# A transformer layer on eight cores: the output projection as three rounded products, bias rows spread one by one, new orders

## The chip, the cores and the metric

The kernel runs on the 8 cores of one Trainium2 chip. Each core computes 8 of the 64 graphs by itself, with a copy of all weights. A run's time is that of the slowest core, in microseconds (us). The cores form two dies (cores 0 to 3 and 4 to 7).

## The reference, cut to what matters

For each graph of 128 nodes with 256 channels, 8 heads of 32 channels and a hidden width of 1024, all in fp32:

```python
nx = layernorm(x, ln1_g, ln1_b)
q, k, v = nx @ Wq + bq, nx @ Wk + bk, nx @ Wv + bv
scores = einsum('bqhd,bkhd->bhqk', q, k) / sqrt(32)
scores = where(adj_mask[:, None], scores, -1e9)
out = einsum('bhqk,bkhd->bqhd', softmax(scores), v)
x = x + out @ Wo + bo
nx = layernorm(x, ln2_g, ln2_b)
x = x + gelu(nx @ W1 + b1) @ W2 + b2
```

## The kernel before, in words

**Tiling.** The 8 graphs of a core are handled in 4 pairs, i = 0 to 3; two graphs are 256 columns. The softmax goes graph by graph, g = 0 to 7, in halves of 4 heads, k = 0 and 1. All weights stay in SBUF. There are 8 PSUM banks, each handed from use to use by semaphores.

**Rounded products.** Most products are made of three: each operand is split into a rounded part (hi, type fp32r) and the rest (lo = value - hi), and hi x hi, lo x hi and hi x lo are summed in a bank. split_product writes the three; project_upper and project_lower, up and down have them in other orders. The output projection (out_projection, L1009), the scores, the weighted values and the transposes are plain fp32 instead.

**A pair's way.** Statistics (pair_stats, variances on VectorE), inv_std on POOL, pair_norm on VectorE (nx), transposed on TensorE, transposed_out on ScalarE, upper_half on VectorE and lower_half on POOL give nt_hi and nt_lo. Then keys, queries and values on TensorE, their copies with biases (values_out adds the bias row bv), scores, scores_out on VectorE (mask and the row's extreme), exps on ScalarE, reciprocals on VectorE, normalise on POOL (L315), weights_transposed on TensorE, weights_out on ScalarE and VectorE, weighted_values on TensorE, heads_out on ScalarE (L468, bank 1 to SBUF), out_projection back into bank 1, residual on VectorE. POOL has added bo to x beforehand (add_out_bias). Then the second norm (stats_2, variances_2, inv_std2, norm_2, transposed_2, n2_out, split_2) and the MLP: up, gelu twice on ScalarE (once rounded, once not), split_h on VectorE, down, outputs. add_mlp_bias on POOL adds b2 to x before outputs. For pairs 0 and 1 the sums of up are copied out of the bank first (up_out).

**The start.** TensorE runs dummy products on the identity, WARM[0] times ahead of x, WARM[1] ahead of the first transposes, WARM[2] behind the bias rows; each dummy product is two instructions. The bias rows bv, bo, b2 are spread over all partitions by spread_biases, with a single row of ones as weights (L890, L892), and copied out by bias_rows_out (L412, L414). The weights of q, k, v are rounded by ScalarE (weights_hi, L418); their rests are made by VectorE (weights_lo, L674) and POOL (L303). The weights of the MLP are rounded by VectorE (mlp_upper, L680) and their rests made by POOL (mlp_lower, L329), eight chunks each.

**What sets the order.** Each engine has one list of calls, written out by hand, and works it off strictly in order. A call first waits for its semaphores; while it waits, all behind it on that engine waits too. The input DMAs are all issued at the start, on SyncE's queue and two on ScalarE's.

## Time and profile before

| | us |
|---|---|
| median of 3 runs | 106.95 |
| lowest and highest run | 106.59, 108.95 |
| the profiled execution, its own time | 106.55 |
| its span on the slowest core (core 5) | 104.8 |
| spans of all cores | 103.5 to 104.8 |
| busy: TensorE, VectorE, ScalarE, POOL | 99.2, 76.3, 74.7, 53.4 |

The span goes from the first to the last instruction of a core; the run's time also holds what lies around it. Busy times of TensorE come from modelled ends and overlap from one instruction to the next, so the distance between two starts says more than a duration. PE is TensorE, PEld its weight loads, DVE VectorE, ACT ScalarE, SP SyncE.

### The profile page before, as it was taken

The page shows a single profiled execution, that of the slowest core. Times are in us where ns is not written, and L with a number is a line of the kernel's source. Part 1 is how long each engine was busy: PE and PEld are TensorE (multiplying, and loading weights), DVE is VectorE, ACT ScalarE, POOL GpSimd, SP SyncE. Part 2 cuts the span into 40 slices and gives each one's busy share as a digit, 9 for nine tenths or more (in the row PEclk, how much of TensorE's full clock was granted, in tenths as well). Part 3 has the DMA queues.
Part 4 walks back from the last instruction along what each step waited for, and adds up shares of the span by engine and source line. Part 5 has one row for each costly group of instructions (what it writes and reads, how often), then busy time and mean ns, then how long its engine had stood idle before and what let it go on. Part 6 is the DMA issues. An engine that isn't in the chain of part 4 may idle for free.

```text
span 104.8 us, 2790 instructions; the slowest of 8 cores (103.5 to 104.8 us)
## 1 busy us (share of the span) xinstructions
PE 99.2 (95%) x942; PEld 93.7 (89%) x942; DVE 76.3 (73%) x287; ACT 74.7 (71%) x243; POOL 53.4 (51%) x66
## 2 busy tenths in 40 slices
PE   4989999799999999999999999999999999999990
PEld 4947989798988999899899997999999999999990
DVE  0378469989999989999899897998455865302551
ACT  3337449999999997994599935919899859307900
POOL 3125369969969999939784969396200000000000
PEclk9995799999999999999999999999999999999999
DMA  2699998000000000000000000000000202000023
GB/s 56 203 236 270 287 321 283 11 3 0 0 6 0 0 6 3 0 0 9 0 3 0 0 0 6 0 6 0 3 0 0 100 22 85 0 0 0 0 87 119
DMA packets 5060, 5.57 MB, mean 53 GB/s; under 512 B 563, under 2 KB 4790, under 8 KB 5046
## 3 DMA queue, kind: packets, MB, share of 16 engines
q1 hardware_dynamic: 4630, 5.00, 15.8%
q10 hardware_dynamic: 416, 0.39, 1.1%
q8 instruction: 8, 0.13, 0.5%
q14 instruction: 6, 0.05, 0.2%
HBM read 4.34 MB, written 1.05 MB: 51 GB/s over the span
## 4 chain that ended last, share of the span: by engine, by line
PE 75%; POOL 10%; ACT 4%; DMA 3%; DVE 2%; issue 2%; POOLq 0%; DVEq 0%
PE bank L1070 22%; PE bank L1051 22%; PE bank L1009 7%; PE bank L986 6%; PE bank L916 4%; POOL pw L315 3%; PE bank L880 3%; DMA xs<-in_x 3%; POOL nt_lo L298 2%; PE bank L972 2%; POOL rstd L290 2%; PE bank L999 2%; PE bank L1023 2%; ACT nt_sb L425 2%; PE bank L922 2%
## 5 line engine op out<-in xcount | busy, mean ns | idle before, releaser
L456 ACT ACTIVATE pw<-pw,min_z 128x128 f32<-128x128 f32 x64 | 24.9, 398 | 2.7 <-DVE min_z L650 2.7
L721 DVE TENSOR_TENSOR h_lo<-h_sb,h_hi 128x256 fp32r<-128x256 f32 x32 | 15.1, 479 | 12.9 <-ACT h_sb L493 12.9
L315 POOL TENSOR_TENSOR pw<-pw,rinv 128x512 f32<-128x512 f32 x16 | 16.7, 1049 | 4.3 <-DVE rinv L658 4.0
L1070 PE MATMUL bank<-mlp_hi,h_hi 128*128 128x256 f32 x64 | 18.4, 288 | 0.2 <-ACT n_sb L475 0.2
L1051 PE MATMUL bank<-n_hi,mlp_hi 128*128 128x256 f32 x64 | 18.6, 291 | 0.0
L1051 PE MATMUL bank<-n_lo,mlp_hi 128*128 128x256 f32 x64 | 18.1, 283 | 0.0
L1070 PE MATMUL bank<-mlp_lo,h_hi 128*128 128x256 f32 x64 | 18.1, 283 | 0.0
L1051 PE MATMUL bank<-n_hi,mlp_lo 128*128 128x256 f32 x64 | 18.1, 283 | 0.0
L1070 PE MATMUL bank<-mlp_hi,h_lo 128*128 128x256 f32 x64 | 18.1, 283 | 0.0
L650 DVE CUSTOM_DVE_ANT_0 pw<-bank,mask_add 128x128 f32<-128x128 f32 x64 | 14.4, 282 | 0.0
L1070 PEld LDWEIGHTS bank<-mlp_hi,h_hi 128*128 128x128 f32 x64 | 12.3, 192 | 0.5 <-DVE h_lo L721 0.4
L456 ACT ACTIVATION_READ_ACCUMULATOR pw<-pw,min_z 128x1 f32 x64 | 12.6, 196 | 0.0
L1051 PEld LDWEIGHTS bank<-n_hi,mlp_hi 128*128 128x128 f32 x64 | 12.3, 192 | 0.1
L1070 PEld LDWEIGHTS bank<-mlp_lo,h_hi 128*128 128x128 f32 x64 | 12.3, 192 | 0.0
L1051 PEld LDWEIGHTS bank<-n_hi,mlp_lo 128*128 128x128 f32 x64 | 12.3, 192 | 0.0
L1070 PEld LDWEIGHTS bank<-mlp_hi,h_lo 128*128 128x128 f32 x64 | 12.3, 192 | 0.0
L1051 PEld LDWEIGHTS bank<-n_lo,mlp_hi 128*128 128x128 f32 x64 | 12.3, 192 | 0.0
L329 POOL TENSOR_TENSOR mlp_lo<-mlp_raw,mlp_hi 128x512 fp32r<-128x512 f32 x8 | 10.7, 1348 | 2.7 <-DVE mlp_hi L680 2.7
L489 ACT ACTIVATE h_hi<-bank,cols 128x256 fp32r<-128x256 f32 x16 | 7.7, 483 | 5.0 <-PE bank L1051 4.9
L986 PE MATMUL bank<-ident,pw 128*128 128x128 f32 x64 | 9.8, 276 | 0.8 <-POOL pw L315 0.6
L916 PE MATMUL bank<-nt_hi,wqkv_hi 128*128 128x256 f32 x32 | 9.5, 318 | 0.0
L493 ACT ACTIVATE h_sb<-bank,cols 128x256 f32<-128x256 f32 x16 | 7.8, 485 | 1.7 <-DVE h_lo L721 1.7
(88 smaller groups left out, 238.4 us busy)
## 6 DMA issues: line engine op xcount, KB each, us to landing
mlp_raw<-in_w SPq DMA_DIRECT2D x2, 1024.0 KB, 10.3
xs<-in_x SPq DMA_DIRECT2D x3, 256.0 KB, 6.6
out<-xs SPq DMA_DIRECT2D x3, 256.0 KB, 2.2
qkv_raw<-in_wk ACTq DMA_DIRECT2D x1, 256.0 KB, 3.7
qkv_raw<-in_wq SPq DMA_DIRECT2D x1, 256.0 KB, 5.2
qkv_raw<-in_wv SPq DMA_DIRECT2D x1, 256.0 KB, 5.3
wo_sb<-in_wo SPq DMA_DIRECT2D x1, 256.0 KB, 7.3
out<-xs SPq DMA_DIRECT2D x2, 128.0 KB, 1.7
```

The source lines that it names most:

```text
L315: nc.gpsimd.tensor_tensor(pw[:, u, hs, :], pw[:, u, hs, :], rinv[:, u, hs].unsqueeze(2).to_broadcast([P, HPT, S]), ALU.mult).then_inc(p_do ...
L329: nc.gpsimd.tensor_tensor(mlp_lo[:, n, part], mlp_raw[:, n, part], mlp_hi[:, n, part].bitcast(FP32), ALU.subtract)\
L456: nc.scalar.activation(pw[:, u, h, :], pw[:, u, h, :], ACT.Exp, bias=min_z[:, u, h:h + 1], scale=-1.0, accum_out=sums[:, u, h:h + 1]).then ...
L489: nc.scalar.activation(h_hi[:, n % HB, :], sums_of, ACT.Gelu, bias=b1_cols[:, f:f + 1]).then_inc(h_hi_done, 1)
L493: nc.scalar.activation(h_sb[:, n % 2, :], sums_of, ACT.Gelu, bias=b1_cols[:, f:f + 1]).then_inc(gelu_done, 1)
L650: nc.vector.tensor_tensor_reduce(out=pw[:, u, h, :], in0=s_ps[j][:, g % 2, k, :], in1=mask_add[:, g, :], scale=-SCALE, scalar=3e38, op0=AL ...
L721: nc.vector.tensor_tensor(h_lo[:, n % HB, :], h_sb[:, n % 2, :], h_hi[:, n % HB, :].bitcast(FP32), ALU.subtract).then_inc(h_lo_done, 1)
L916: nc.tensor.matmul(dst, w[:, n, k, m * P:(m + 1) * P], nt_hi[:, i % 2, k, :], start=(k == 0 and w is wqkv_hi), stop=False)
L986: mm = nc.tensor.transpose(pt_ps[:, h, :], pw[:, g % NB, HPT * k + h, :], ident[:, :])
L1009: mm = nc.tensor.matmul(wo_ps[:, b, :], oT[:, b, k, :], wo_sb[:, k, :], start=(k == 0), stop=(k == KT - 1))
L1051: mm = nc.tensor.matmul(up_ps(i, f), a[:, k, outs], b[:, i % 2, k, :], start=(n == 0), stop=(n == len(terms) - 1))
L1070: mm = nc.tensor.matmul(y_ps(i, j), a[:, n % HB, toks], b[:, f, :], start=(f == 0 and u == 0), stop=(f == FT - 1 and u == 2))
```

## The change

- The output projection becomes three rounded products per block. heads_out writes the rounded part oT_hi; VectorE's new heads_lower subtracts it from the same bank and writes oT_lo, and only then out_projection may start. wo is rounded by ScalarE (out_weights_hi) and its rest made by POOL (out_weights_lo), once.
- Each bias row has its own semaphore, its own product (spread_bias) and its own copy. The first is spread ahead of the first transposes, the other two between the upper and the lower products of K; ScalarE copies the first ahead of weights_hi(K).
- The dummies: 10 products ahead of x as before, 4 behind the first transposes, none elsewhere.
- The lists of calls of POOL, ScalarE, VectorE and TensorE have new orders. No DMA is moved; the three of the bias rows signal separately.

In the diff, declarations of semaphores, the raised counts of rows_done and the last orders of VectorE (outputs(i) some calls sooner) are left out.

```diff
--- before.py
+++ after.py
@@ -37,7 +37,7 @@
...
     NB = 2
-    WARM = (10, 1, 2)
+    WARM = (10, 4, 0)
     assert S == P and H == 2 * P and HPT == 4 and FT == 8 and PAIRS == 4
@@ -95,7 +95,10 @@
...
         pT = sb("pT", [P, 2, HEADS, S])
-        oT = sb("oT", [P, 2, KT, S])
+        oT_hi = sb("oT_hi", [P, 2, KT, S], F32R)
+        oT_lo = sb("oT_lo", [P, 2, KT, S], F32R)
+        wo_hi = sb("wo_hi", [P, KT, H], F32R)
+        wo_lo = sb("wo_lo", [P, KT, H], F32R)
 
@@ -145,6 +148,9 @@
...
 
+        def rows_ps(n):
+            return bank[2 + n % 2][:, 0:H]
+
         def t2_ps(i):
@@ -167,7 +173,7 @@
...
         cols_in = sem("cols_in")
-        bias_in = sem("bias_in")
+        bias_in = [sem("bv_in"), sem("bo_in"), sem("b2_in")]
         ones_done = sem("ones_done")
@@ -247,7 +256,7 @@
...
             for n, row in enumerate((bv, bo, b2)):
-                sp.dma_start(bias_one[:, n, :], row.partition_broadcast(1)).then_inc(bias_in, 16)
+                sp.dma_start(bias_one[:, n, :], row.partition_broadcast(1)).then_inc(bias_in[n], 16)
             load_wide(qkv_raw[:, Q, :, :], wq, qkv_in[Q])
@@ -316,8 +325,13 @@
...
 
+            def out_weights_lo():
+                pool.wait_ge(wo_hi_done, 1)
+                nc.gpsimd.tensor_tensor(wo_lo[:, :, :], wo_sb[:, :, :], wo_hi[:, :, :].bitcast(FP32),
+                                        ALU.subtract).then_inc(wo_lo_done, 1)
+
             def add_out_bias(i):
-                pool.wait_ge(rows_done, 1)
+                pool.wait_ge(rows_done, 2)
                 pool.wait_ge(nx_done, 2 * i + 2)
@@ -363,39 +377,40 @@
...
             normalise(1, 1)
+            out_weights_lo()
             inv_std(3)
+            normalise(2, 0)
+            masks(3)
             mlp_lower(0)
-            normalise(2, 0)
-            mlp_lower(1)
             normalise(2, 1)
-            mlp_lower(2)
             lower_half(3)
             normalise(3, 0)
+            mlp_lower(1)
             normalise(3, 1)
+            mlp_lower(2)
+            inv_std2(0)
+            add_out_bias(1)
             normalise(4, 0)
-            inv_std2(0)
+            normalise(4, 1)
             mlp_lower(3)
-            normalise(4, 1)
-            masks(3)
-            add_out_bias(1)
             normalise(5, 0)
...
             add_out_bias(2)
-            add_mlp_bias(0)
             inv_std2(1)
...
             normalise(6, 1)
+            mlp_lower(4)
+            normalise(7, 0)
+            normalise(7, 1)
+            mlp_lower(5)
+            inv_std2(2)
+            add_out_bias(3)
+            mlp_lower(6)
+            inv_std2(3)
+            mlp_lower(7)
+            add_mlp_bias(0)
             add_mlp_bias(1)
-            normalise(7, 0)
-            add_out_bias(3)
-            normalise(7, 1)
-            inv_std2(2)
             add_mlp_bias(2)
-            mlp_lower(4)
-            mlp_lower(5)
-            mlp_lower(6)
-            mlp_lower(7)
-            inv_std2(3)
             add_mlp_bias(3)
@@ -408,10 +423,7 @@
...
                 act.wait_ge(rows_mm, n + 1)
-                if n == 0:
-                    nc.scalar.activation(bias_rows[:, 0:2, :], halves_of(2), ACT.Copy).then_inc(rows_done, 1)
-                else:
-                    nc.scalar.activation(bias_rows[:, 2, :], bank[3][:, 0:H], ACT.Copy).then_inc(rows_done, 1)
+                nc.scalar.activation(bias_rows[:, n, :], rows_ps(n), ACT.Copy).then_inc(rows_done, 1)
 
@@ -465,7 +477,13 @@
...
                 act.wait_ge(pv_mm, i + 1)
-                nc.scalar.activation(oT[:, :, :, :], o_ps, ACT.Copy).then_inc(o_out, 1)
+                if i > 0:
+                    act.wait_ge(wo_mm, i)
+                nc.scalar.activation(oT_hi[:, :, :, :], o_ps, ACT.Copy).then_inc(o_hi_done, 1)
+
+            def out_weights_hi():
+                act.wait_ge(wo_in, 16)
+                nc.scalar.activation(wo_hi[:, :, :], wo_sb[:, :, :], ACT.Copy).then_inc(wo_hi_done, 1)
 
@@ -493,15 +511,16 @@
...
 
+            bias_rows_out(0)
             weights_hi(K)
             first_upper()
+            first_transposed_out()
             weights_hi(Q)
-            bias_rows_out(0)
             bias_rows_out(1)
-            first_transposed_out()
+            bias_rows_out(2)
             keys_out(0, [0])
+            keys_out(0, [1])
             weights_hi(V)
-            keys_out(0, [1])
             transposed_out(1)
@@ -512,32 +531,33 @@
...
             exps(1, 4, 8)
+            out_weights_hi()
             weights_out(1)
...
             queries_out(2)
+            heads_out(0)
             exps(2, 7, 8)
+            exps(3, 0, 1)
+            transposed_out(3)
             weights_out(2)
-            transposed_out(3)
-            exps(3, 0, 1)
-            heads_out(0)
             exps(3, 1, 3)
...
             exps(4, 6, 8)
+            queries_out(3)
             exps(5, 0, 3)
-            queries_out(3)
             exps(5, 3, 4)
-            weights_out(4)
             exps(5, 4, 5)
             heads_out(1)
+            weights_out(4)
             n2_out(0)
             exps(5, 5, 8)
+            weights_out(5)
             exps(6, 0, 1)
             exps(6, 1, 2)
-            weights_out(5)
             exps(6, 2, 8)
@@ -545,20 +565,20 @@
...
             nc.scalar.activation(early[:, 1:2], ident[:, 0:1], ACT.Gelu)
+            weights_out(7)
             gelu(0, 0)
             gelu(0, 1)
-            weights_out(7)
-            n2_out(2)
             heads_out(3)
             gelu(0, 2)
+            n2_out(2)
             gelu(0, 3)
...
             gelu(1, 0)
+            gelu(1, 1)
             n2_out(3)
-            gelu(1, 1)
             gelu(1, 2)
@@ -663,6 +683,13 @@
...
 
+            def heads_lower(i):
+                dve.wait_ge(o_hi_done, i + 1)
+                if i > 0:
+                    dve.wait_ge(wo_mm, i)
+                nc.vector.tensor_tensor(oT_lo[:, :, :, :], o_ps, oT_hi[:, :, :, :].bitcast(FP32),
+                                        ALU.subtract).then_inc(o_out, 1)
+
             def residual(i):
@@ -735,25 +762,26 @@
...
             first_lower(0)
+            first_lower(1)
             pair_stats(1)
             variances(1)
-            first_lower(1)
             weights_lo(Q, 0)
...
             scores_out(0, 0)
+            scores_out(0, 1)
             pair_stats(2)
-            scores_out(0, 1)
             variances(2)
             reciprocals(0, 0)
+            scores_out(1, 0)
             values_out(0)
-            scores_out(1, 0)
             reciprocals(0, 1)
             pair_norm(2)
+            scores_out(1, 1)
             reciprocals(1, 0)
-            scores_out(1, 1)
+            mlp_upper(0)
             pair_stats(3)
@@ -761,102 +789,105 @@
...
             scores_out(2, 0)
-            mlp_upper(0)
             scores_out(2, 1)
+            mlp_upper(1)
+            reciprocals(2, 0)
             weights_out(1)
-            reciprocals(2, 0)
             scores_out(3, 0)
             pair_norm(3)
-            mlp_upper(1)
+            scores_out(3, 1)
+            reciprocals(2, 1)
+            heads_lower(0)
+            upper_half(3)
             mlp_upper(2)
-            reciprocals(2, 1)
-            scores_out(3, 1)
-            upper_half(3)
             values_out(2)
...
             scores_out(4, 0)
+            scores_out(4, 1)
             weights_out(2)
-            scores_out(4, 1)
             reciprocals(3, 1)
             residual(0)
-            reciprocals(4, 0)
             stats_2(0)
             stats_2(1)
+            reciprocals(4, 0)
             variances_2(0)
+            scores_out(5, 0)
             mlp_upper(3)
             weights_out(3)
+            mlp_upper(4)
             reciprocals(4, 1)
-            scores_out(5, 0)
             scores_out(5, 1)
             norm_2(0)
+            heads_lower(1)
+            scores_out(6, 0)
+            values_out(3)
+            split_2(0)
             reciprocals(5, 0)
-            values_out(3)
-            scores_out(6, 0)
+            reciprocals(5, 1)
             weights_out(4)
-            split_2(0)
-            reciprocals(5, 1)
             residual(1)
+            scores_out(6, 1)
             stats_2(2)
             stats_2(3)
+            up_out(0, 0)
             variances_2(1)
-            up_out(0, 0)
+            mlp_upper(5)
             weights_out(5)
-            scores_out(6, 1)
+            reciprocals(6, 0)
             up_out(0, 1)
-            reciprocals(6, 0)
             up_out(0, 2)
...
             reciprocals(6, 1)
-            mlp_upper(4)
             scores_out(7, 0)
             scores_out(7, 1)
+            heads_lower(2)
             up_out(0, 3)
...
             weights_out(6)
-            residual(2)
             reciprocals(7, 1)
             up_out(1, 0)
+            residual(2)
             stats_2(4)
...
             variances_2(2)
-            mlp_upper(5)
+            split_h(0, 0)
+            weights_out(7)
             up_out(1, 1)
-            split_h(0, 0)
+            up_out(1, 2)
             norm_2(2)
-            up_out(1, 2)
-            weights_out(7)
+            mlp_upper(6)
+            heads_lower(3)
             up_out(1, 3)
             split_h(0, 1)
+            split_h(0, 2)
             split_2(2)
-            split_h(0, 2)
-            mlp_upper(6)
-            mlp_upper(7)
             residual(3)
...
             stats_2(7)
+            split_h(0, 3)
             variances_2(3)
-            split_h(0, 3)
             split_h(0, 4)
             split_h(0, 5)
+            split_h(0, 6)
             norm_2(3)
-            split_h(0, 6)
+            mlp_upper(7)
             split_h(0, 7)
...
@@ -884,12 +915,12 @@
...
 
-            def spread_biases():
+            def spread_bias(n):
                 pe.wait_ge(ones_done, 1)
-                pe.wait_ge(bias_in, 48)
-                nc.tensor.matmul(bank[2][:, :], ones_one[:, :], bias_one[:, 0:2, :], start=True, stop=True)\
-                    .then_inc(rows_mm, 1)
-                nc.tensor.matmul(bank[3][:, 0:H], ones_one[:, :], bias_one[:, 2, :], start=True, stop=True)\
+                pe.wait_ge(bias_in[n], 16)
+                if n > 1:
+                    pe.wait_ge(rows_done, n - 1)
+                nc.tensor.matmul(rows_ps(n), ones_one[:, :], bias_one[:, n, :], start=True, stop=True)\
                     .then_inc(rows_mm, 1)
@@ -1002,12 +1033,11 @@
...
             def out_projection(i):
-                pe.wait_ge(wo_in, 16)
+                pe.wait_ge(wo_lo_done, 1)
                 pe.wait_ge(o_out, i + 1)
                 for b in range(2):
-                    for k in range(KT):
-                        mm = nc.tensor.matmul(wo_ps[:, b, :], oT[:, b, k, :], wo_sb[:, k, :],
-                                              start=(k == 0), stop=(k == KT - 1))
+                    mm = split_product(wo_ps[:, b, :], lambda k: oT_hi[:, b, k, :], lambda k: oT_lo[:, b, k, :],
+                                       lambda k: wo_hi[:, k, :], lambda k: wo_lo[:, k, :], range(KT))
                 mm.then_inc(wo_mm, 1)
@@ -1077,12 +1107,14 @@
...
             pe.wait_ge(x_in[0], 16)
+            spread_bias(0)
+            transposed(0)
             warm_up(WARM[1])
-            transposed(0)
-            spread_biases()
+            project_upper(K, k_ps(0, 0), 0, 0)
             warm_up(WARM[2])
-            project_upper(K, k_ps(0, 0), 0, 0)
             project_upper(K, k_ps(0, 1), 0, 1)
+            spread_bias(1)
+            spread_bias(2)
             project_lower(K, k_ps(0, 0), 0, 0)
@@ -1116,16 +1148,16 @@
...
             values(3)
-            weights_transposed(4, 0)
             weighted_values(1)
             scores(3)
+            weights_transposed(4, 0)
             transposed_2(0)
...
             out_projection(1)
+            up(0, 0)
             weights_transposed(5, 0)
-            up(0, 0)
+            up(0, 1)
             weights_transposed(5, 1)
-            up(0, 1)
             up(0, 2)
@@ -1134,15 +1166,15 @@
...
             up(1, 0)
+            weights_transposed(7, 0)
             up(1, 1)
-            weights_transposed(7, 0)
+            weights_transposed(7, 1)
             up(1, 2)
-            weights_transposed(7, 1)
+            weighted_values(3)
             up(1, 3)
             transposed_2(2)
-            weighted_values(3)
+            out_projection(3)
             down(0, 0)
-            out_projection(3)
             down(0, 1)
...
             up(2, 0)
```

## Rows read from the trace of the kernel before

**Rows 1.** The page: busy us (share) x instructions; granted clock in 40 slices, in tenths.

```profile
PE 99.2 (95%) x942; PEld 93.7 (89%) x942; DVE 76.3 (73%) x287; ACT 74.7 (71%) x243; POOL 53.4 (51%) x66
...
PEclk9995799999999999999999999999999999999999
```

**Rows 2.** Chain of waits, core 5: start us, us, engine and line, x instructions.

```profile
8.10 0.56 PE bank L892 x2
...
9.80 1.71 PE bank L916 x8
...
19.11 1.02 POOL pw L315
...
33.74 1.73 PE bank L1009 x8
...
36.89 0.44 PE bank L986 x4
...
39.20 1.44 PE bank L880 x12
...
44.21 1.86 PE bank L1009 x8
```

**Rows 3.** Windows, core 5: stretch and its us, busy us of each engine (x instructions).

```profile
20.00:30.00 10.00, 9.62 (x124) 8.78 (x125) 9.38 (x50) 9.80 (x40) 8.16 (x10) 1.00 0.01 2
30.00:48.00 18.00, 18.00 (x209) 16.70 (x208) 16.98 (x80) 17.20 (x71) 15.68 (x16) 1.00 0.01 2
48.00:66.00 18.00, 17.80 (x191) 16.75 (x190) 16.17 (x55) 12.34 (x41) 14.36 (x15) 1.00 0.01 2
```

**Rows 4.** The list of cores: span and mean granted clock.

```profile
core 0: 104.3 us, clock 1.000
...
core 5: 104.8 us, clock 0.984
core 6: 104.4 us, clock 1.000
```

**Rows 5.** Groups by line: shapes, count, busy us, mean ns, idle before.

```profile
L329 POOL TENSOR_TENSOR mlp_lo<-mlp_raw,mlp_hi 128x512 fp32r<-128x512 f32 x8 | 10.7, 1348 | 2.7 <-DVE mlp_hi L680 2.7
...
L670 DVE TENSOR_TENSOR xs<-bank,xs 128x512 f32<-128x512 f32 x4 | 2.7, 676 | 0.0
...
L418 ACT ACTIVATE wqkv_hi<-qkv_raw 128x512 fp32r<-128x512 f32 x3 | 1.9, 629 | 2.1 <-DMA qkv_raw<-in_wk 1.7 <-DMA qkv_raw<-in_wq 0.4
...
L414 ACT ACTIVATE bias_rows<-bank 128x256 f32<-128x256 f32 x1 | 0.4, 377 | 0.0
```

**Rows 6.** Timeline of VectorE, core 5, near 46 us: start us, us, instruction.

```profile
45.36 0.69 DVE L707 TENSOR_TENSOR n_lo<-n_sb,n_hi 128x512 fp32r<-128x512 f32 x1
```

**Rows 7.** Timeline of the start, core 5; idle before and releaser in brackets.

```profile
5.82 0.73 DVE L605 TENSOR_SCALAR nx<-xs,mv,rstd 128x256 f32<-128x256 f32 x2 [1.17 <-POOL rstd L290]
...
6.28 0.76 PE L906 MATMUL bank<-ident,nx 128*128 128x128 f32 x4 [0.47 <-DVE nx L605]
...
7.16 0.55 DVE L618 TENSOR_SCALAR nt_hi<-bank,cols 128x256 fp32r<-128x256 f32 x1
...
9.45 0.56 PE L916 MATMUL bank<-nt_hi,wqkv_hi 128*128 128x256 f32 x1
...
11.27 0.74 DVE L605 TENSOR_SCALAR nx<-xs,mv,rstd 128x256 f32<-128x256 f32 x2 [0.60 <-POOL rstd L290]
...
13.39 0.60 PE L906 MATMUL bank<-ident,nx 128*128 128x128 f32 x4
```

**Rows 8.** Timeline of the start, core 0, from 4 us on.

```profile
3.60 2.98 PE L885 MATMUL bank<-ident 128*128 128x128 f32 x13
...
6.11 0.63 ACT L418 ACTIVATE wqkv_hi<-qkv_raw 128x512 fp32r<-128x512 f32 x1 [2.96 <-DMA qkv_raw<-in_wk]
...
11.62 0.74 DVE L605 TENSOR_SCALAR nx<-xs,mv,rstd 128x256 f32<-128x256 f32 x2 [0.60 <-POOL rstd L290]
...
12.64 0.60 PE L906 MATMUL bank<-ident,nx 128*128 128x128 f32 x4
```

17 lines of the change are left out of this document (10 added, 7 removed).

## The prediction

> **What bounds the kernel now.** I read first the page's shares: TensorE is busy for 99.2 of 104.8 us, and its clock line falls in two of the forty slices, between 8 and 13 us [rows 1]. Then the chain of waits [rows 2]: up to about 20 us it changes engine all the time, POOL's scaling at 19.11 being a late step of it, for which TensorE's transposes wait. From 29.5 us on it is TensorE almost alone, instruction behind instruction, to the last addition. So what TensorE saves after 29.5 us is saved at the end, if VectorE, ScalarE and POOL can hand things over as much sooner. The windows by stage say how doubtful that is [rows 3]: from 20 to 66 us VectorE is busy for 9.38 of 10, 16.98 of 18 and 16.17 of 18 us, idle for 3.5 us in all. It is the second bound. The list of cores says which core sets the time [rows 4]: core 5 with 104.8 us at a mean clock of 0.984, against 104.4 for the slowest core at full clock. I ask of each edit what it does to TensorE's sum, to VectorE's, and to the first 13 us on either kind of core.
>
> **1. The output projection, on TensorE.** Before, one projection is 4 plain fp32 products, each run as 2 instructions: 8 in 1.73 us, one of the four 1.86 (the other two are again 1.73) [rows 2]. Together 7.05 us, 0.216 an instruction. After, one is 12 rounded products of 128x128 by 128x256, the form that values() has already: 12 in 1.44 us [rows 2], 0.12 each. Four are 5.76 us. Saved: 1.29 us, 0.29 to 0.42 each.
> The row thus shows 0.43 us for a plain product and 0.36 for three rounded ones. A rule weighed against it: the Trainium skill (FP8 and Floating Point Precision, section TensorE Precision Notes) says that true fp32 takes four passes through the array. Four at the rounded product's 0.12 would be 0.48 a product, and the saving by that rule 1.9 us; the row's 0.43 speaks against it, and the sum goes by the row.
>
> **2. The new work beside it.** VectorE gets four subtractions out of a bank with a second operand in SBUF. The nearest row is the residual, of the same size and kinds: 676 ns [rows 5]; 4 x 0.68 = 2.7 us, three of them before 60 us. ScalarE's heads_out keeps its duration, and ScalarE gets one rounding of wo, by the copies of the q, k, v weights 0.63 us [rows 5], hidden beside the exponentials. POOL gets the rest of wo; mlp_lower has its kinds and its size: 1.35 us [rows 5]. It stands where mlp_lower(0) stood, which moves back, so the next scaling isn't late; from 60 us POOL is idle anyway.
> The projection now waits for ScalarE's copy and then the subtraction, 1.3 us behind the last weighted_values. Between those two TensorE has 1.9 us or more of other work in each of the four places (for the fourth it is up(1,3), 12 products at 0.12, and four transposes, 0.44 [rows 2]), so the chain itself is covered. What is not covered is what queues behind the subtraction on VectorE: the scores' masking, values_out and split_2, for which TensorE waits.
> I walked the queues through 25 to 60 us with the durations of before. At the second projection TensorE is 0.7 us ahead (0.29 + 0.42). It now goes straight to up(0,0), as weights_transposed(5,0), 0.44 us, has been moved behind it. up(0,0) needs split_2(0), whose subtraction ended at 46.05 before [rows 6]. The new order puts heads_lower(1), scores_out(6,0) and values_out(3) ahead of it, and the second transposes come only 0.5 us sooner: I get 45.6 us for its end, and TensorE there at 45.1. So it idles 0.5 us, and is ahead by 0.3 rather than 0.7. The same happens mildly at the second transposes of pair 1 and at up(1,0) (0.3 us each), where VectorE carries heads_lower(2) too: about 0.1 us ahead is left. Behind 57 us VectorE has room; the third projection's 0.29 is partly in that, the fourth's 0.29 comes whole, and down(0,0) no longer waits for ScalarE's n2_out, as the projection now stands ahead of it. Net of parts 1 and 2: -0.7 us. Bounds: -1.3 (nothing taken back) and +1.7 (all of the three subtractions, 3 x 0.67, on the path, and only the last projection's 0.3 saved).
>
> **3. The start.** Before, TensorE spreads all bias rows behind the first transposes, and K's product begins at 9.45 us though the last of what it reads ended at 7.71 [rows 7]. After, bias 0 comes before the transposes, eight dummy instructions behind them, biases 1 and 2 (two instructions each, 0.28 us apiece [rows 2], so about 1.0 us) between K's upper and lower products, where TensorE would wait for the rests anyway. That by itself is a gain. But ScalarE's queue now starts with the copy of bias row 0, and weights_hi(K) stands behind it. It waits for TensorE's dummies.
> On core 0 the dummies run at the low clock: 13 instructions in 2.98 us [rows 8], some 0.21 each, where four transposes of the same size take 0.44 at the high one [rows 2]. Twenty of them end at about 5.9 us, bias 0 with twice the columns at about 6.75, the copy (377 ns [rows 5]) at 7.3, weights_hi(K) at 7.9, where it had started at 6.11 [rows 8]: 1.1 us late. Behind it on VectorE come weights_lo(K), the first halves and rests, and only then the statistics of pair 1, with both first_lower ahead of them now. Its nx goes from 11.62 to about 12.75, and the transposes of pair 1 end at about 13.8 instead of 13.24: +0.55 us. From there the lateness goes through to the end, as the cores of before show: core 5 transposes pair 1 at 13.39, core 0 at 12.64 [rows 7, 8], 0.75 apart, and their spans are 0.5 apart [rows 4].
> On core 5 the dummies reached the high clock sooner, and VectorE was held by nx of pair 0 until 6.55 in any case: nx of pair 1 comes at about 11.9 instead of 11.27 [rows 7], but the transposes had waited till 13.39 behind products at the low clock (8 in 1.71 us, 0.21 each instead of 0.12 [rows 2]). Without that dip they come at 12.3: -1.0 us.
>
> **4. Orders.** masks(3), mlp_upper and mlp_lower are moved into other gaps. mlp_upper(7) now comes behind norm_2(3), and mlp_lower(7) behind it, which I put 0.6 us ahead of down(0,6): no cost; if that cover goes, TensorE stands there for as long. add_mlp_bias lands after POOL's other work, some 8 us before outputs(0) reads it: nothing. No DMA is moved.
>
> **The sum.** Core 6, the slowest at full clock, had 104.4: + 0.5 - 0.7 = 104.2 us. Core 5 gets 104.8 - 1.0 - 0.7 = 103.1 and no longer counts. The slowest goes from 104.8 to 104.2, -0.6. The profiled execution took 106.55 us, 1.75 more than its span; it lies 0.4 under the median of the runs shown (106.95) and by their lowest (106.59). 106.55 - 0.6 = 105.95; as one of the three runs was a good deal above the others, I take 105.9.
>
> **The rivals.**
> A. All comes through. VectorE's 3.5 us of idle time between 20 and 66 us hold the three subtractions, and the start costs nothing, as weights_hi(K) was early on most cores. Then 104.4 - 1.3 + 0 = 103.1 us of span, 104.85 in time, to 104.3 if the wait for POOL at 20 us goes too. For it: POOL waited for rinv and VectorE for TensorE in several places, so there is some play. Against it: the idle time is not where the subtractions stand.
> B. Slower: VectorE becomes the bound from 25 to 57 us. The place is split_2(0) and norm_2(1); the price is three subtractions of 0.67 less the last projection's 0.3, +1.7, and the start's +0.5: 104.4 + 2.2 = 106.6 us of span, 108.35 in time; with a core at the low clock again 109.1. It decides from the point where VectorE reaches split_2(0) later than before: 46.05 plus the start's shift. Against it: masking and mlp_upper have been moved forward into gaps.
> C. The clock. On core 5 TensorE stood for 0.47 us ahead of the first transposes [rows 7] and then ran bias products that read one row, and after these came the low level, 1.2 GHz, for K's product: 0.21 us an instruction [rows 2]. After the change it stands too: for K's halves at about 8.5, for Q's rests at about 11.2. If one core falls to the low level there, that core is 0.75 us later (the 13.39 against 12.64 above): 105.95 + 0.7 = 106.6. The Trainium skill (TensorE: Matmul & The Clock Gate, section What's actually happening) calls the throttled state the default, which activity releases: by that rule the four dummies behind the transposes help and the new waits harm; the trace agrees so far that two of eight cores fell after such a stretch.
>
> **Numbers.** Forecast 0.45, A 0.26, B 0.17, C 0.12. Predicted 105.9 us. The forecast's own range is 105.3 to 106.5. For 8 in 10 I take in C, most of A and the lesser half of B: 104.4 to 107.4. A measurement of this kernel tells about 2% from no change, 2.1 us: faster than 104.8 is a good half of A, 0.14; slower than 109.1 needs B with the clock or a worse one, 0.07; within 2% 0.79.
>
> **What would show it.** Right: the projection 12 instructions in 1.44 us; heads_lower near 0.68; weights_hi(K) starting after 6.3 us on every core; the transposes of pair 1 ending at 13.5 to 14 on cores like 0; gaps of 0.3 to 0.5 us on TensorE ahead of up(0,0) and the second transposes of pair 1. Wrong: no gap there (A), or gaps of over 0.6 ahead of each of them (B); heads_lower near 1 us; K's product starting no sooner than 9.4 on core 5; low clock between 8 and 13 us (C).

## The result, and the profile after

The changed kernel takes 107.69 us (median of 4 runs, 107.51 to 107.80), the kernel before, on the same chip, 106.89 us (median of 4, 106.59 to 108.95). The ratio is 1.0089, with an interval of 1.0063 to 1.0114: about 0.9% slower. The prediction was 105.9 us with a range of 104.4 to 107.4, a little faster; the time lies outside the range and on the other side of the kernel before. (Here and below, ratios leave out the runs in which one die was disturbed or that lie over 1.5% above the fastest of their kernel, which leaves two runs of e1 and too few of e14.)

The profiled execution took 107.51 us, with a span of 105.7, so 1.8 us lie around it, as before. Its page, slowest core 1: busy us (share) x instructions, and the granted clock in 40 slices:

```profile
PE 99.2 (94%) x962; PEld 93.6 (89%) x962; DVE 78.8 (75%) x291; ACT 75.5 (71%) x245; POOL 55.7 (53%) x67
...
PEclk9999999999999999999999999999999999999999
```

Beside [rows 1]: VectorE has 2.5 us more, as costed, and the clock falls nowhere. TensorE's busy time stays at 99.2 us though the projection is shorter; it holds modelled ends, so what the projection saves is read below from distances. The list of cores says that no one core is to blame: the fastest of the eight is at 104.9 us, above the slowest of before [rows 4].

```profile
core 0: 104.9 us, clock 1.000
core 1: 105.7 us, clock 0.999
...
core 5: 104.9 us, clock 1.000
core 6: 105.7 us, clock 0.999
core 7: 105.2 us, clock 1.000
```

Over the eight cores the mean span goes from 104.26 to 105.35 us. The chain of waits of core 1 (start us, us, engine and line) shows where: in the first 21 us.

```profile
1.52 4.62 PE bank L916 x20
6.15 0.87 PE bank L923 x2
...
7.43 0.53 ACT wqkv_hi L430
...
20.26 1.02 POOL pw L324
21.32 0.66 PE bank L1017 x4
...
31.87 1.43 PE bank L911 x12
...
40.16 1.63 PE bank L911 x12
...
44.53 0.61 ACT pT L476
45.27 0.63 PE bank L1017 x4
45.90 1.43 PE bank L911 x12
47.32 1.68 PE bank L1081 x12
...
56.69 1.58 PE bank L911 x12
58.27 1.61 PE bank L1081 x12
...
64.63 1.63 PE bank L1081 x12
...
66.69 1.43 PE bank L911 x12
```

L916 are the dummies, L923 the bias row, L430 weights_hi(K), L324 the scaling of sample 0. The first weights_transposed (L1017) starts at 21.32 us. On the same core before:

```profile
19.30 0.66 PE L986 MATMUL bank<-ident,pw 128*128 128x128 f32 x4 [0.56 <-POOL pw L315]
```

That is 2.0 us later, where I had 0.55 for the start. The four projections (L911 at 31.87, 45.90, 56.69 and 66.69) take 5.87 us instead of 7.05. And VectorE's and POOL's timelines of core 1 at the start (us, us, line; idle before in brackets) hold what I had not seen:

```profile
12.98 1.68 DVE L625 TENSOR_SCALAR nx<-xs,mv,rstd 128x256 f32<-128x256 f32 x2 [1.35 <-POOL rstd L299]
```

```profile
13.25 1.26 POOL L312 TENSOR_TENSOR wqkv_lo<-qkv_raw,wqkv_hi 128x512 fp32r<-128x512 f32 x1 [0.30 <-ACT wqkv_hi L430]
```

The normalisation of pair 1 took 0.74 us before on every core [rows 7, 8]. Now it takes 1.68 us on six of eight, since POOL computes V's rests at the same time, and TensorE's second two transposes wait 0.77 us for it. The other two, cores 2 and 3, begin it at 13.28 us, when POOL isn't yet at V's rests, and it takes 0.74.

### The profile page after: what moved, and what is told of

It reads as the page before. It is cut to its first block, busy times and chain, and to the rows that moved or that the text cites. A ratio compares the mean times of both kernels' runs of the same rounds, so it can differ in the third digit from the quotient of the medians.

```text
span 105.7 us, 2845 instructions; the slowest of 8 cores (104.9 to 105.7 us)
## 1 busy us (share of the span) xinstructions
PE 99.2 (94%) x962; PEld 93.6 (89%) x962; DVE 78.8 (75%) x291; ACT 75.5 (71%) x245; POOL 55.7 (53%) x67
## 4 chain that ended last, share of the span: by engine, by line
PE 82%; POOL 7%; ACT 4%; issue 4%; DVE 1%; POOLq 0%
PE bank L1081 22%; PE bank L1100 22%; PE bank L911 10%; PE bank L1017 8%; PE bank L916 4%; PE bank L1030 4%; PE bank L947 4%; PE bank L1003 3%; PE bank L953 2%; ACT wqkv_hi L430 1%; PE bank L1053 1%; POOL nt_lo L307 1%; POOL xs L336 1%; POOL rstd L299 1%; ACT nt_sb L437 1%
## 5 line engine op out<-in xcount | busy, mean ns | idle before, releaser
L748 DVE TENSOR_TENSOR h_lo<-h_sb,h_hi 128x256 fp32r<-128x256 f32 x32 | 16.0, 516 | 10.5 <-ACT h_sb L511 10.4
L324 POOL TENSOR_TENSOR pw<-pw,rinv 128x512 f32<-128x512 f32 x16 | 16.8, 1054 | 4.7 <-DVE rinv L678 4.6
L468 ACT ACTIVATION_READ_ACCUMULATOR pw<-pw,min_z 128x1 f32 x64 | 14.0, 219 | 0.0
L1017 PE MATMUL bank<-ident,pw 128*128 128x128 f32 x64 | 10.0, 278 | 0.9 <-POOL pw L324 0.4
L947 PE MATMUL bank<-nt_hi,wqkv_hi 128*128 128x256 f32 x32 | 8.8, 297 | 0.3 <-DVE wqkv_lo L701 0.3
L1017 PEld LDWEIGHTS bank<-ident,pw 128*128 128x128 f32 x64 | 7.0, 140 | 2.1 <-issue 1.0
```

Of the source, the lines that this page charges most:

```text
L324: nc.gpsimd.tensor_tensor(pw[:, u, hs, :], pw[:, u, hs, :], rinv[:, u, hs].unsqueeze(2).to_broadcast([P, HPT, S]), ALU.mult).then_inc(p_do ...
L468: nc.scalar.activation(pw[:, u, h, :], pw[:, u, h, :], ACT.Exp, bias=min_z[:, u, h:h + 1], scale=-1.0, accum_out=sums[:, u, h:h + 1]).then ...
L748: nc.vector.tensor_tensor(h_lo[:, n % HB, :], h_sb[:, n % 2, :], h_hi[:, n % HB, :].bitcast(FP32), ALU.subtract).then_inc(h_lo_done, 1)
L947: nc.tensor.matmul(dst, w[:, n, k, m * P:(m + 1) * P], nt_hi[:, i % 2, k, :], start=(k == 0 and w is wqkv_hi), stop=False)
L1017: mm = nc.tensor.transpose(pt_ps[:, h, :], pw[:, g % NB, HPT * k + h, :], ident[:, :])
```

## The experiments

**Theory S**, made from this comparison: the changed start costs more than the whole gain, in three parts: (a) weights_hi(K) stands behind the copy of bias row 0; (b) pair 1's normalisation meets POOL's rests of V; (c) on some cores TensorE comes up to its high pace late (theory C in the expectations; its rival there, W, is chance or the number of dummies). **Rival M**: the middle (subtractions, new orders) is what is slower; for the subtractions the expectations call it theory V. "Like cores" are the single spans of cores with a clock over 0.99, in the runs compared; the kernel before has 103.9 us there, and 104.9 on the 47 spans of 216 whose mean clock is lower, at 0.98; beside all the runs it is 146 of 560. In e1 and e3 the two numbers are those of two kinds of cores. The last two columns cut the one profiled execution of each kernel in two on each core, at the start of its first weights_transposed: "start" is that time, "rest" is from there to the end of the last product, both as means of the eight cores.

| run | built from | us | ratio to before [95%] | like cores, mean | start | rest |
|---|---|---|---|---|---|---|
| before | | 106.73 to 106.97 | 1 | 103.9 | 19.45 | 81.97 |
| changed | | 107.69 | 1.0089 [1.0063, 1.0114] | 105.4 | 20.91 | 81.82 |
| e7 | before + start | 107.79 | 1.0116 [1.0081, 1.0151] | 105.6 | 20.68 | 82.03 |
| e4 | changed, old start | 106.33 | 0.9942 [0.9910, 0.9974] | 103.6 | 19.84 | 81.77 |
| e1 | changed, copy late | 107.38 | 0.9904, of 2 runs only | 103.4 or 105.5 | 19.51 | 81.76 |
| e2 | changed, V's rests late | 107.21 | 1.0030 [0.9994, 1.0066] | 104.6 | 19.93 | 81.75 |
| e3 | both | 107.39 | 1.0082 [1.0052, 1.0112] | 103.4 or 105.5 | 19.40 | 81.76 |
| e5 | e1, bias rows in the middle | 107.35 | 1.0073 [1.0042, 1.0105] | 104.0 | 19.99 | 81.77 |
| e6 | e1, 2 dummies more | 106.29 | 0.9973 [0.9955, 0.9991] | 103.9 | 19.68 | 81.78 |
| e10 | e3, 2 dummies more | 106.39 | 0.9966 [0.9931, 1.0002] | 104.0 | 19.58 | 81.76 |
| e11 | e10, 2 dummies fewer behind | 106.32 | 0.9984 [0.9962, 1.0006] | 103.9 | 19.38 | 81.76 |
| e12 | e4, 2 dummies more | 106.19 | 0.9946 [0.9917, 0.9975] | 103.8 | 19.24 | 81.77 |
| e8 | before + rounded projection | 111.59 | 1.0469 [1.0368, 1.0570] | 108.0 | 19.25 | 86.10 |
| e9 | e4, plain projection | 109.33 | 1.0236 [1.0154, 1.0319] | 105.6 | 19.41 | 83.77 |
| e13 | e12, scaling waits | 106.50 | 0.9983 [0.9963, 1.0004] | 104.1 | 19.16 | 82.05 |
| e14 | e9, scaling waits | 113.60 | none | 104.9 | 20.11 | 83.01 |
| e15 | e8, two moved | 110.01 | 1.0276 [1.0233, 1.0320] | 106.6 | 19.15 | 84.83 |

Within one run the rest differs by 0.16 us at most from core to core, so it tells kernels apart that the times don't. (For e8 it is the mean of seven cores: on core 7 it is 87.60, as the clock falls there at 68 to 72 us, to 0.67 in the mean of that stretch, around TensorE's stand of 1.7 us.)

### The start alone, and all but the start

e7 puts the changed start (bias rows one by one, dummies, the copies' and halves' order) into the kernel before:

```diff
-    WARM = (10, 1, 2)
+    WARM = (10, 4, 0)
...
+            bias_rows_out(0)
             weights_hi(K)
             first_upper()
+            first_transposed_out()
             weights_hi(Q)
-            bias_rows_out(0)
             bias_rows_out(1)
+            bias_rows_out(2)
```

> The kernel before with nothing but the changed start: bias row 0 ahead of the transposes, dummies 10, 4, 0, the other two between K's products, ScalarE's copy of row 0 at its head, first_lower(1) ahead of the statistics. Theory S: slower than the kernel before by what the changed kernel loses and a bit more, as the rounded projection and the later orders are absent: 107.9 to 108.2, ratio 1.011 to 1.014. Theory V: 106.9, as before.

e4 takes the same lines back in the changed kernel, all else kept.

> The changed kernel with the whole start of the kernel before: bias rows spread together behind the first transposes, dummies 10, 1, 2, ScalarE's and VectorE's old order up to keys_out(0). What is left of the change is the rounded projection and the orders behind the start. Theory S: the rest of the change is worth -0.3 to -0.7 us, so 106.3 to 106.6 against 106.9 for the kernel before. Theory V: 107.4 or more, as the subtractions are still there.

Measured: the start alone +1.2% (107.79 us, a little under the time expected and inside the ratio), all the rest -0.6%, as expected. The two make 1.0057, the whole change 1.0089, which is the same within the intervals. Rival M falls as the cause of the loss: the rest is a gain, of 0.3 us on like cores. The two columns of the profiled executions say the same more sharply: the changed kernel reaches the first weights_transposed 1.46 us later on the mean core and then needs 0.15 us less, and e4, with the old start, 0.20 less, shorter on every core; e7's rest is that of before within 0.06.

### The parts of the start

e1, the copy behind the weights' copies; e2, V's rests behind the normalisation; e3, both:

```diff
-            bias_rows_out(0)
             weights_hi(K)
             first_upper()
             first_transposed_out()
             weights_hi(Q)
+            bias_rows_out(0)
...
             inv_std(1)
+            pool.wait_ge(nx_done, 4)
             weights_lo(V, slice(0, 2))
```

> The changed kernel (107.69 us; ratio 1.009), with ScalarE's copy of bias row 0 moved from the head of its list to behind weights_hi(Q). Theory S (the start costs the time, by the weights of K waiting for the bias row, and nx of pair 1 then colliding with POOL's rest of V's weights): weights_hi(K) starts when its DMA has landed, 4.4 to 6.1 us, the statistics of pair 1 some 0.7 us sooner, and the first scaled transposes (weights_transposed(0,0)) at 19.8 to 20.5 instead of 20.4 to 21.3; 106.9 us, or 106.2 if the collision goes with it. Theory V (VectorE's four subtractions are what costs, the start is beside the point): no change, 107.6.

> The changed kernel with one wait more: POOL makes the rests of V's weights only when both nx of pair 1 are there. Theory S: the pair of nx takes 0.74 us on every core instead of 1.68 on six of eight, the transposes of pair 1 end some 0.8 us sooner on those, and the time falls by 0.5 to 0.8 to about 107.0. If POOL's later rest of V then holds up values(0), half of it comes back. Theory V: no change, 107.6. If the 1.68 us has another cause than POOL, nx stays at 1.68.

> The two edits together. Theory S: 106.1 us, 1.5 less than the changed kernel, as the slowest core's first scaled transposes come at about 19.8. Theory V: 107.6.

e2 shows part (b) by itself. VectorE's timeline of its core 1, and POOL's:

```profile
12.39 0.74 DVE L626 TENSOR_SCALAR nx<-xs,mv,rstd 128x256 f32<-128x256 f32 x2 [1.35 <-POOL rstd L299]
```

```profile
13.27 1.27 POOL L312 TENSOR_TENSOR wqkv_lo<-qkv_raw,wqkv_hi 128x512 fp32r<-128x512 f32 x1 [0.91 <-DVE nx L626]
```

With POOL standing, the same two instructions take 0.74 us again, on all eight cores, and the mean span of all runs falls from 105.4 to 104.6. The time gains only 0.5 us (107.21, for about 107.0 expected), as 22 of 80 spans are still at 104.9 or more.

e1 did more than move a copy. The normalisation starts sooner (at 11.16 to 11.86 us on six cores) and takes 0.73 to 0.74 us on all eight: the collision with V's rests is gone without e3's wait, and e3 has the same spans as e1. So on these cores part (b) followed from part (a). Both times missed what was expected (106.9 or 106.2 for e1, 106.1 for e3), through part (c), which neither edit touches.

e1 splits the cores in two kinds: 62 of 80 spans at 103.9 or less, 16 at 104.9 or more. Its profile has one of each; TensorE's timeline of core 4 (span 105.6) and of core 6 (103.2), start us, us, line:

```profile
6.08 1.22 PE L923 MATMUL bank<-bias_one,ones_one 1*128 1x256 f32 x2
7.23 1.11 PE L937 MATMUL bank<-ident,nx 128*128 128x128 f32 x4
8.14 1.91 PE L916 MATMUL bank<-ident 128*128 128x128 f32 x8
9.70 0.56 PE L947 MATMUL bank<-nt_hi,wqkv_hi 128*128 128x256 f32 x1
```

```profile
5.73 0.69 PE L923 MATMUL bank<-bias_one,ones_one 1*128 1x256 f32 x2
6.37 0.76 PE L937 MATMUL bank<-ident,nx 128*128 128x128 f32 x4
6.97 1.06 PE L916 MATMUL bank<-ident 128*128 128x128 f32 x8
7.84 0.35 PE L947 MATMUL bank<-nt_hi,wqkv_hi 128*128 128x256 f32 x1
```

On core 4 the bias row takes 1.22 us instead of 0.69, eight dummies 1.91 instead of 1.06, and K's product starts 1.9 us later. The recorded granted clock is 1.00 in both cases, so that this is the lower of the two levels I read only from the durations, which are those of the recorded falls. This is part (c). The cores whose bias row ran at the slow pace to its end (1.22 us) stay slow until about 10 us: cores 2 and 3 of the changed kernel, 4 and 5 of e1, 4 of e3. Reaching it at the slow pace isn't enough: on core 1 of the changed kernel the dummies end just as late (6.15 us), but the bias row takes 0.93 and the transposes behind it are fast (0.66). As the time is that of the slowest of eight cores, one core in five is enough to show in nearly every run: in e1 and e3 most cores gain 2 us and the time 0.3.

e6 leaves bias row 0 where it is and starts with 12 dummies (two instructions each) instead of 10; e5 moves all three rows between K's upper and lower products, with 11.

```diff
-    WARM = (10, 4, 0)
+    WARM = (12, 4, 0)
```

> e1's kernel, bias row 0 still ahead of the first transposes, with 12 dummy products ahead of x instead of 10. Theory C: the one-row product comes 0.85 us later on a core at the low clock, which has mostly risen by then, so late cores get rare; the transposes come some 0.4 to 0.8 us later on cores at the low clock instead; 105.9 to 106.4 us. Rival W as chance alone: a late core in nearly each run, 107.3 or more.

> From e1: two kinds of core, 103.0 to 104.3 us of span and 105.3 to 105.7, the latter with all of the first 9.7 us at the low clock. This kernel is e1's with all three bias rows spread between K's upper and lower products, none ahead of the first transposes, and 11 dummy products ahead of x as long as before instead of 10. Theory C (the one-row bias product ahead of the transposes leaves TensorE too little worked when the clock is about to rise, and one core in five then stays low until 9.7 us): no core above 104.5, the slowest-of-eight about 103.8, time 105.5 us. Rival W (late cores come from the number of dummies or from chance alone, as before): some core at 105.4 in nearly each run, 107.3 us.

In e6 one core of 80 is at 104.9 or more, and that one by part (b): its normalisation takes 1.79 us. The time is 106.29, 1.4 us better than the changed kernel. So the late cores come from what stands ahead of the rise. Whether that is the one-row product or the number of dummies is not told apart: every kernel with late cores has the row and 10 dummies ahead of the first transposes, and those without have 12 and the row (e6, e10, e11) or at least 11 and no row (before, e4, e5, e12). e5 missed. It has no late core, but the recorded falls are back on 13 of 40, at 105.4 us each. Its core 2 by windows (stretch, busy us of each engine, granted clock, DMA):

```profile
10.00:11.00 1.00, 0.87 (x5) 0.56 (x5) 0.40 (x1) 0.54 (x2) 0.84 (x3) 1.00 1.07 280
11.00:12.00 1.00, 1.00 (x8) 1.00 (x8) 0.73 (x2) 0.95 (x3) 0.24 (x1) 0.75 0.98 332
12.00:13.00 1.00, 1.00 (x6) 1.00 (x6) 0.33 (x2) 0.64 (x2) 0.22 (x1) 0.50 1.07 334
```

It falls to 0.50, the level of 1.2 GHz, between 11 and 12 us, behind six instructions of one-row products (8.88 to 10.80 us). In one block the rows are often followed by a fall, before as in e5; in the kernels that spread them apart, hardly ever.

e10 has all three cures, e11 fewer dummies behind the first transposes, e12 the old start with two dummies more (each called a pair in the expectations, as it is two instructions):

> The changed kernel with all three cures of the start: the copy of bias row 0 behind the weights' copies on ScalarE, 12 pairs of dummies instead of 10, and POOL's rests of V behind the second normalisation of pair 1. The run with the first two had 106.29 and its slowest cores were those with a normalisation of 1.79 us (105.0). With the third cure no core has it: I expect spans of 103.1 to 104.6, a time of 106.0 to 106.3 and a ratio of 0.992 to 0.997. If the normalisation beside POOL is not the cause of the slow cores, nothing changes: cores of 105.0 remain, 106.3.

> The same with 2 pairs of dummies behind the first transposes instead of 4. If the start is bound by TensorE's own order there (12 + 4 pairs ahead of K's product), K's product begins 0.3 to 0.5 us sooner and the time is 0.2 to 0.4 us less, 105.7 to 106.0. If it is bound by what K's product reads (halves by VectorE), nothing moves: 106.0 to 106.3. If the four pairs keep the clock at its high level, falls come back on some cores: spans of 105 and a time of 107.

> The changed kernel with the whole old start, but 12 pairs of dummies ahead of the first transposes instead of 10. In the run with 10 pairs (106.33) the four cores whose dummies ended at 5.97 to 6.24 us fell to the low level at 8 to 13 us and had spans of 104.5 to 104.8, and the four whose dummies ended at 6.57 didn't fall and had 103.6 to 104.0. If the stand of TensorE ahead of the first transposes is what precedes the fall, two more pairs close it: no falls, spans of 103.4 to 104.2, 105.6 to 106.0 us, ratio 0.986 to 0.992. If the one-row bias products alone precede it, the falls stay: 106.3 to 106.6.

e10 and e11 gained nothing on e6 (106.39 and 106.32, just above what was expected), and e11's clock falls on no core, so two of the four dummies behind the transposes can go without a fall. In e6's profile only one core of eight had the stretched normalisation (1.79 us), so there was little to cure; in e10's profile the spans follow the end of the dummies instead (6.01 us on the core of 103.3, 7.00 on the two of 104.4 and the one of 104.6). e12 came true in its mechanism, with 1 fall in 80 instead of 20, and missed its time (105.6 to 106.0 expected), as the later end of the dummies takes 0.2 us of it back on like cores: 106.19 against 106.33. e4 and e12 are not told apart. Both are 0.5% faster than the kernel before and the best that I have.

### The middle

e8 puts only the rounded projection into the old orders, its new work in the gaps that looked nearest; e9 takes only the projection out of e4 (out_weights_hi, out_weights_lo and the four heads_lower go, and the plain products come back), and so leaves the new orders. Two of e8's six new calls:

```diff
             inv_std(3)
+            out_weights_lo()
             mlp_lower(0)
...
             split_2(2)
+            heads_lower(3)
```

> The kernel before with nothing but the rounded projection: rounding and rest of wo, heads_out in halves, one subtraction a pair put in near where the next values_out or split stands, all other orders and the start as before. If TensorE's saving of 1.2 us came through it would be 105.7; as VectorE has little room between 20 and 58 us and no order was adapted I expect half or more back: 106.2 to 107.2, ratio about 1.00. Theory V has it at 107.5 or more.

> The changed kernel with the old start and with the old plain projection: only the new orders of the engines are left of the change. Its partner is the run with the old start and the rounded projection, 106.33 us, like cores 103.59 us of span. If the orders carry the rest of the change and the projection's saving of 1.19 us on TensorE is eaten by the four subtractions on VectorE (my theory), the span of a core at full clock is 103.4 to 104.2 and the ratio to the kernel before 0.99 to 1.00. If the rounded projection is worth its full saving within these orders, the like cores are at 104.6 to 104.9, and the orders alone cost 0.7 to 1.0 us against the kernel before (103.9). If the subtractions cost more than the products save, they are below 103.4.

Both were far off. By the rest column the projection alone, placed like this, costs 4.1 us and the orders alone 1.8 us, and together they gain 0.2 (on like cores 4.1, 1.6 and 0.3). Neither part may be priced without the other. e8's waits of TensorE on core 1 (engine line <- releaser: us, times, longest):

```profile
PE bank L910 <- DVE oT_lo L689: 2.1, 2, 1.7
PE bank L1016 <- POOL pw L321: 2.0, 2, 1.4
```

The fourth subtraction stands on VectorE behind split_2(2) and holds the projection up for 1.7 us; the rest of wo and mlp_lower(0), two instructions of 1.3 us, stand on POOL ahead of a scaling that TensorE needs, 1.4 us. And VectorE's normalisations are stretched again. norm_2(0), the second normalisation of pair 0, by the timelines of VectorE on core 1, first in e4, then in e9:

```profile
40.08 1.53 DVE L726 TENSOR_SCALAR nx<-xs,mv,rstd 128x256 f32<-128x256 f32 x2
```

```profile
41.62 2.49 DVE L700 TENSOR_SCALAR nx<-xs,mv,rstd 128x256 f32<-128x256 f32 x2
```

In the kernel before norm_2(0) took 0.90 us on this core, and those of pairs 1 to 3 take 0.73 to 0.80 in all of them. In e9 two scalings of POOL (40.46 to 42.68) and mlp_lower (42.65) lie beside it. So I asked whether this stretching is the rest of the loss. e13 and e14 let POOL's scaling wait for it (sample 4's first in e12, its second in e9), e15 moves e8's two culprits:

```diff
+            pool.wait_ge(nx2_done, 1)
             normalise(4, 0)
```

> The changed kernel with the old start and 12 pairs of dummies (106.19 us, like cores 103.82) and one wait more: POOL begins the scaling of sample 4 only when VectorE has normalised pair 0 for the second time. Theory P (VectorE's tensor_scalar and POOL stand in each other's way): the normalisation takes 0.74 us instead of 1.52, VectorE is 0.8 us ahead behind it; the scaling starts 0.5 us later. If VectorE is what the middle hangs on, like cores come to 103.2 to 103.6, the time to 105.6 to 106.0. If the scaling hangs as much, nothing moves: 106.1 to 106.3. If the normalisation keeps 1.5 us with POOL idle, theory P falls.

> The run with the plain projection in the new orders (109.33 us, like cores 105.60, normalisation 2.49 us beside two scalings) with a wait of POOL's second scaling of sample 4 for that normalisation. Theory P: the normalisation takes at most 1.2 us, TensorE's wait of 0.65 us ahead of the second transposes goes, like cores come to 104.3 to 104.9 and the time to 107.5 to 108.2. If the new orders themselves cost the 1.6 us, the time stays at 109 to 109.5.

> The kernel before with the rounded projection (111.59 us, like cores 108.00) and two instructions moved: POOL's rest of wo ahead of inv_std(3) instead of behind it, and the fourth subtraction ahead of split_2(2) instead of behind it. There TensorE waited 1.7 us for the fourth subtraction and 1.43 us for the scaling of sample 2. If these two waits are the loss, the like cores come to 104.9 to 106.0 and the time to 107.8 to 109.0. If the old orders as a whole don't hold the four subtractions, the waits turn up elsewhere and the time stays above 110.

The stretching itself is POOL's doing: with POOL waiting norm_2(0) takes 0.80 us in e13 and 0.73 in e14. What it is worth differs. In e14 it is worth 0.8 us: the rest goes from 83.77 to 83.01, with all eight cores within 0.04 of each other (the times of e14, 108.15 to 117.63 us, say little). TensorE's wait of 0.65 us ahead of the second transposes is gone. Of the 1.8 us that the orders cost alone, 1.0 remain, which no run takes apart. In e13 it is worth less than nothing: the time goes from 106.19 to 106.50 and the rest from 81.77 to 82.05, longer on every core, as the scaling, 0.5 us later, is what TensorE waits for there. POOL's timeline of core 1:

```profile
40.98 2.04 POOL L324 TENSOR_TENSOR pw<-pw,rinv 128x512 f32<-128x512 f32 x2 [0.55 <-DVE nx L727]
```

e15 wins back 1.4 of e8's 4.1 us on like cores (1.3 by the rest column): the wait for the fourth subtraction shrank from 1.7 to 0.5 us, and that for the scaling stayed at 1.4, since out_weights_lo and mlp_lower(0) both still stand ahead of it. I had taken the move past inv_std(3) for the cure; as both instructions still stand ahead of the scaling, it could not be. Some 2.7 us of the loss remain, 1.4 of them at that scaling; the rest I can't assign.

## Why the prediction was wrong, step by step

**What bounds the kernel**: the two stages were named rightly, TensorE from 29.5 us on, and a chain through all engines before. But I weighed the first as the place of the change and the second as a side matter. It was the other way round.

**1. The projection**: right. 0.12 us an instruction, 5.87 us for four, 1.18 us saved where 1.29 was said. By the rule weighed against it, an estimated 1.9 us would have been saved; the row was the better guide.

**2. The new work beside it**: the durations were right (a subtraction takes 0.65 to 0.69 us, and VectorE's total grows by 2.5), the net was not: -0.2 us by the rest column and -0.3 on like cores (e4 against before) for -0.7. The places of the loss were partly others. Ahead of up(0,0) I saw no wait of 0.5 us; instead TensorE waited 0.34 us for ScalarE's copy of pT ahead of the weights_transposed in front of the second projection, as two of these now stand with only four transposes between them. TensorE's timeline in e4, core 1:

```profile
41.75 0.66 PE L1019 MATMUL bank<-ident,pw 128*128 128x128 f32 x4
42.25 0.60 PE L1055 MATMUL bank<-ident,nx 128*128 128x128 f32 x4
43.19 0.63 PE L1019 MATMUL bank<-ident,pw 128*128 128x128 f32 x4 [0.34 <-ACT pT L479]
```

Core 1 allows the whole account, as its first weights_transposed starts at 19.30 us before and in e4, and its last product ends at 101.28 and 101.06. The projections save 1.19 us, and two waits of before are gone (0.35 together, one of them the wait for n2_out that I had named). Against that, the three groups of transposes around the wait for pT take 2.00 us instead of 1.47, and four runs of 12 products take 1.6 to 1.7 us instead of 1.44, up(0,0) among them (in the chain shown further up those at 40.16, 47.32, 58.27 and 64.63), about 0.8 us together. No view names what holds these four up; each is under 0.25 us. That leaves -0.2. So I had the kind of loss ahead of up(0,0), with 0.2 us for 0.5, and missed that it comes in small pieces in many places. That norm_2(0) grows from 0.90 to 1.53 us, because POOL's work now lies beside it, my walk through the queues could not show either, as it took every duration from before; e13 says that this growth is not what costs time there.

**3. The start**: this step failed. The direction of its first half was right: weights_hi(K) starts after 6.3 us on every core (6.34 to 7.62), and K's product starts sooner on six cores (7.95 to 8.79 us). The size was off by a factor of nearly three: +1.5 us on the mean core at the first weights_transposed (19.45 to 20.91), for +0.55. The term that failed is what the collision of two engines adds behind the later normalisation, which I had at nothing: in e2, where only the collision is taken away, the mean core is at 19.93, +0.5, and the transposes of pair 1 end at 13.4 to 13.9 us, much as I had said. What I left out:
- The normalisation of pair 1 starts 1.3 us later on the mean core (11.40 to 12.70) and so came beside V's rests on POOL: +0.94 us on six cores. I had listed what is queued behind it, and not what runs beside it, and took its 0.74 us from before.
- On cores 2 and 3 TensorE came up late, with K's product at 9.70 us, and the same normalisation starts at 13.28, 1.7 to 2.0 us later than before.

The second half, that the falls of the clock vanish, was right: none in 32 spans of the changed kernel, and 47 in 216 of the kernel before (146 in 560 beside all runs). It was worth 1.0 us on those cores, as said. But I set it against core 5 alone and let core 6 with +0.5 be the slowest; in truth the mean core is 1.1 us slower.

**4. Orders**: costed at nothing. e9 shows that this isn't a number one can give: alone they cost 1.6 us on like cores, and under the rounded projection they are what makes it pay (e8 to e4, 4.4 us on like cores).

**The rivals.** None of them was the case. A's sign, no clear gap ahead of up(0,0), came, but its 104.85 needed a start that costs nothing and all of the projection's saving. B had the sign and +1.7 us at split_2(0) from VectorE; the middle was faster, not slower. C had a fall of the clock behind the rows; none is recorded, but its kin, a late rise, is in the runs. The start stood in all four sums with +0.5 or 0, and had no rival of its own: that is why the range missed the time.

## What to carry to other kernels

When an edit moves work in a stage whose chain changes engine at each step, price it by who will run beside whom, not only by who is queued behind whom: here a start that costs 0.5 us without the overlap (e2) cost 1.5 with it. The warning stood in the trace of before, outside the rows that I read: the cast to n_hi in split_2(2) takes 1.2 us on all eight cores, where the other three take 0.42, and on core 1 two mlp_lower of POOL (62.44 to 65.15 us) lie beside it:

```profile
64.22 1.22 DVE L705 CAST n_hi<-n_sb 128x512 fp32r<-128x512 f32 x1 [0.21 <-ACT n_sb L475]
```

With eight cores and the slowest as the time, a mishap on one core in five costs nearly its full price, and a gain on the other four next to nothing. And an order that was made for a new operation belongs to it: halves of such a change, tried singly, both looked bad here (+4.1 and +1.6 us on like cores), and the whole is a gain (-0.3). The +4.1 is that of one placement; two moved calls took 1.4 off it (e15).

## What the runs showed of the hardware

- **VectorE's tensor_scalar beside POOL.** Two of 128x256 take 0.74 us with POOL idle, 1.68 beside one subtraction of POOL (1.26 us), 2.49 beside POOL's scalings. The Trainium skill (SBUF — State Buffer, section Who interferes with whom) says that VectorE in its two-port mode and GpSimd lock each other out for a whole instruction. The trace agrees in kind. Taken strictly it would put the second of the two behind 14.51 us, to end near 14.88; it ended at 14.66, and as POOL's spans are rough I leave the difference. A cast shows the same: 1.24 us for 0.42 in e8 and 1.22 before, with mlp_lower beside it.
- **A late rise and a fall are two things.** Cores on which the first one-row product ran at the slow pace to its end kept it until about 10 us (bias row 1.22 us for 0.69, K's product 9.70 for 7.84). Cores that had risen fell, to 0.50, behind the one-row products in one block: 47 of 216 before, 20 of 80 in e4, 13 of 40 in e5, and with two dummies more ahead of them 1 of 80 (e12). With the rows spread apart it was 2 of 544 (the changed kernel, e1, e2, e3, e6, e7, e10, e11). The block alone doesn't do it: of the eight cores that fell in the profiled executions of before, e4 and e5, seven had stood for 0.26 to 0.67 us ahead of the first transposes, and of the sixteen others three had; nor does the stand, as core 1 of before stood for 0.89 and didn't fall. Core 7 of e8 falls at 68 to 72 us, around a stand of 1.7 us and with no one-row product near. The late rise leaves the recorded granted clock at 1.00, so it is seen by durations alone.
- **The rounded product** is 0.12 us an instruction, three for a product, against 0.216 for the plain one, two for a product: 0.36 us for 0.43, and 0.3 us for each projection of four.
